# Table making moved between the blocks of stage 1, with operands split over PSUM and SBUF, in a two-stage kernel

## The edit

The setup keeps only what stage 1 needs (`batch_t`, `w2hi`, `w2lo`). VectorE's table work becomes a generator, `tables`, of which some steps run in each block of stage 1: a block adds 1.0 us of room, a step takes its estimated length from it. Many intermediates lie in PSUM, so that an operation has one operand there and one in SBUF. The square root on ScalarE gives way to an integer start and three Newton steps on VectorE. The power table on GpSimd is seeded with the square roots, so that the later weighting of it falls away. For blocks 56 to 89 VectorE makes the time mask and GpSimd the power table. ScalarE's sines and tanh come at block 19, TensorE's transposes at blocks 8 and 50, its products at block 108, and GpSimd's first two sets of stage 2 matrices at block 124. The parameter loads are reordered over two queues, and `D` is added to the first tap in a store of its own.

```diff
+        TURN_1, WAVES, TURN_2, PRODUCTS = 8, 19, 50, 108
+        TABLES, LEVELS, TAPS, STATES = TURN_2 + 6, TURN_2 + 40, PRODUCTS + 2, B * NBLK - 4
+        def pool_masks(n):
+            return min(n, TABLES) + max(0, n - LEVELS)
+        def vector_masks(n):
+            return n - pool_masks(n)
+        def mask_of(eng, n, u):
+            return eng.tensor_scalar(tmask[u % 4][:, :], time_row[:, u % NBLK * BLK:(u % NBLK + 1) * BLK],
+                                     batch_col[u // NBLK][:, 1:2], None, ALU.is_lt)
...
         @block.gpsimd
...
+            def power_table():
+                pool.wait_ge(l_seeded, 1)
...
+                    for dst, a, b, op in ((re, top_re, top_im, ALU.subtract), (im, top_im, top_re, ALU.add)):
+                        link(pool.tensor_tensor(tmp[0][:, t, :], re[:, low, :], a, ALU.mult), False)
+                        if m > 1:
+                            yield
+                        link(pool.tensor_tensor(tmp[1][:, t, :], im[:, low, :], b, ALU.mult))
...
             def blocks_pool(i):
                 for u in range(BPI * NBLK):
                     n = i * BPI * NBLK + u
-                    time_mask(n, u)
+                    if pool_masks(n + 1) > pool_masks(n):
+                        time_mask(n, u)
+                    if n >= TABLES:
+                        next(table, None)
+                    if n == STATES:
+                        pool.wait_ge(x1_ready, 1)
+                        powers(pool, 0, 0)
+                        step_matrices(pool, 0, 0)
+                        powers(pool, 1, 1)
                     if n >= 2:
                         add_x((n - 2) // (BPI * NBLK), (u - 2) % (BPI * NBLK))
...
-            pool.wait_ge(tables_ready, 1)
-            powers(pool, 0, 0)
-            step_matrices(pool, 0, 0)
-            powers(pool, 1, 1)
...
         @block.scalar
...
+            def seed_waves():
+                act.wait_ge(waves_in, 1)
+                act.activation(hs[4], hs[2], ACT.Sin, scale=TWO_PI).then_inc(waves, 1)
+                act.activation(hs[5], hs[2], ACT.Sin, scale=TWO_PI / 2).then_inc(waves, 1)
+                act.activation(seed_im[:, :, :], seed_im[:, :, :], ACT.Sin, scale=TWO_PI).then_inc(waves, 1)
+                act.activation(seed_re[:, :, :], seed_re[:, :, :], ACT.Sin, scale=TWO_PI).then_inc(waves, 1)
+                act.activation(hp[6], par[:, RHO, 0, :], ACT.Tanh, scale=-0.5).then_inc(waves, 1)
+                act.activation(turns_ps, seed[:, :, :], ACT.Tanh, scale=-0.5).then_inc(waves, 1)
...
+                    if n == WAVES:
+                        seed_waves()
...
         @block.vector
...
-            dve.wait_ge(l_ready, 1)
-            x_table(link, dve, slice(0, 16), slice(0, XCH), tmp, to_pe)
-            dve.wait_ge(to_pe, 4)
-            dve.wait_ge(x1_ready, 1)
-            weighted(link, dve, slice(0, CH), tmp)
+            dve.wait_ge(bias_made, 1)
+            copy(batch_t[:, :, 2:4], bias_ps.rearrange("p (c b) -> p b c", c=2))
             dve.drain().then_inc(batch_ready, 1)
...
+            def tables():
+                SMALL, WIDE = 0.2, 0.7
+                n_, q_, r_ = ex[0], ex[1], ex_r[:, :]
...
+                for a in range(2):
+                    ts(par[:, F, a, :], aim[:, :], dt, ALU.mult, 1.0 / (2 * math.pi), ALU.mult, waits=False)
+                    ts(par[:, RHO, a, :], ar, dt, ALU.mult)
+                    yield 2 * SMALL
...
+                yield from until(TURN_1 + 1)
+                dve.wait_ge(rows1_turned, 1)
...
+                yield from until(WAVES + 1)
+                dve.wait_ge(waves, 6)
...
+                def root(o, x):
+                    safe, y, t = (m[:, :] for m in root_t)
+                    ts(safe, x, TINY, ALU.max)
+                    yield SMALL
+                    copy(t, safe.bitcast(I32))
+                    yield SMALL
+                    ts(root_i[:, :], t, 0.5, ALU.mult, float(0x1FBD1DF5), ALU.add)
+                    yield SMALL
+                    last = root_i[:, :].bitcast(F32)
+                    for k in range(3):
+                        link(dve.reciprocal(hp[4], last))
+                        yield SMALL
+                        tt(hp[4], hp[4], x, ALU.mult)
+                        yield SMALL
+                        tt(hp[4], hp[4], last, ALU.add)
+                        yield SMALL
+                        ts(o if k == 2 else y, hp[4], 0.5, ALU.mult)
+                        yield SMALL
+                        last = y
...
+                def seed_levels():
+                    dve.wait_ge(rows2_turned, 1)
+                    copy(l_re[:, 0, :], par_ps[ROOT_RE], waits=False)
+                    copy(l_im[:, 0, :], par_ps[ROOT_IM], waits=False)
+                    dve.drain().then_inc(l_seeded, 1)
...
+                for at in range(0, 16, 4):
+                    rows = slice(at, at + 4)
+                    tt(spare_ps, l_re[:, rows, :], row(ALPHA), ALU.mult, waits=False)
+                    yield WIDE
+                    tt(tmp[1], l_im[:, rows, :], row(BETA), ALU.mult)
+                    yield WIDE
+                    tt(x1[:, rows, :], spare_ps, tmp[1], ALU.add)
+                    yield WIDE
...
             def blocks(i):
...
                         mask_block(n - 2, (u - 2) % (BPI * NBLK))
-                    if i == 0 and u >= NBLK:
-                        kernel_taps(u - NBLK)
+                    now[0] = n
+                    room[0] += 1.0
+                    if vector_masks(n + 1) > vector_masks(n):
+                        time_mask(n, u)
+                        room[0] -= 0.55
+                    while room[0] > 0:
+                        spent = next(steps_, None)
+                        if spent is None:
+                            room[0] = 0
+                        else:
+                            room[0] -= spent
+            steps_, room = tables(), [0]
...
         @block.tensor
...
-            pe.wait_ge(l_ready, 1)
-            keep_clock(bank[5][:, 0:2 * CH], w2hi[:, :, :].rearrange("p a c -> p (a c)"), 40)
-            pe.wait_ge(x1_ready, 1)
...
                     hidden(i, n, u)
-                    if n == 1:
+                    if n == TURN_1:
+                        pe.wait_ge(consts, 1)
+                        pe.wait_ge(par1_ready, 1)
+                        turn_rows(bank[7][:, 2 * CH:4 * CH], (F, RHO), rows1_turned)
+                    if n == TURN_2:
+                        pe.wait_ge(par2_ready, 1)
+                        turn_rows(bank[6], (ALPHA, BETA, ROOT_RE, ROOT_IM), rows2_turned)
+                    if n == PRODUCTS:
                         kernel_products()
```

More of the change, by code:

```diff
@@ L85, in session_and_state_space_layer @@
         w2lo = sb("w2lo", [P, 2, CH], BF16)
-        ex = [sb(f"ex{i}", [P, MODES + 1]) for i in range(4)]
+        ex_r = sb("ex_r", [P, MODES + 1])
+        ex_y = sb("ex_y", [P, MODES + 1])
+        hs = [sb(f"hs{i}", [P, MODES])[:, :] for i in range(12)]
         ex_i = sb("ex_i", [P, MODES + 1], I32)
-        hv = [sb(f"hv{i}", [P, MODES]) for i in range(12)]
+        root_t = [sb(f"root_t{i}", [P, MODES]) for i in range(3)]
+        root_i = sb("root_i", [P, MODES], I32)
         par = sb("par", [P, NPAR, 2, MODES])
-        par_t = sb("par_t", [P, NPAR, CH])
         l_re = sb("l_re", [P, 16, CH])
@@ L101, in session_and_state_space_layer @@
         seed_im = sb("seed_im", [P, NPOW, CH])
-        seed_t = [sb(f"seed_t{i}", [P, NPOW, CH]) for i in range(2)]
+        whole_t = sb("whole_t", [P, NPOW, CH])
         turn_t = sb("turn_t", [P, CH, 4])
@@ L148, in session_and_state_space_layer @@
         mid_ps = [bank[4], bank[5]]
+        ex = [bank[6][:, k * (MODES + 1):(k + 1) * (MODES + 1)] for k in range(2)]
+        hp = {k: bank[6][:, at * MODES:(at + 1) * MODES] for at, k in enumerate((3, 4, 1, 2, 8, 9, 10, 11))}
+        hp.update({k: bank[7][:, at * MODES:(at + 1) * MODES] for at, k in enumerate((5, 6, 7))})
+        turns_ps = bank[6][:, CH:4 * CH].rearrange("p (k h) -> p k h", h=CH)
+        rows_ps = bank[7][:, 2 * CH:4 * CH].rearrange("p (k h) -> p k h", h=CH)
+        par_ps = {k: bank[6][:, at * CH:(at + 1) * CH] for at, k in enumerate((ALPHA, BETA, ROOT_RE, ROOT_IM))}
+        bias_ps = bank[7][:, 0:2 * B]
+        taps_ps = bank[7]
+        spare_ps = bank[7][:, :].rearrange("p (r h) -> p r h", h=CH)
         up_ps = bank[0]
@@ L178, in session_and_state_space_layer @@
         mask_ready = sem("mask_ready")
+        mask_made = sem("mask_made")
         hid_ready = sem("hid_ready")
@@ L230, in w_count @@
             return (b - s) * (16 // BPI) + 16
[L232 to L238, removed]
         def powers(eng, j, q):
@@ L314, in load_weights @@
                              ).then_inc(w_loaded[s], 16)
[L316 to L319, removed]
+            load_block(0, 0, 0)
+            sp.wait_ge(sid_in, 16)
+            load_weights(0, 0)
+            for q in range(1, NBLK):
+                load_block(0, 0, q)
```

(196 more changed lines are left out.)

402 lines of the change are left out of this document (281 added, 121 removed).

## What the kernel has to compute

```python
h = jnp.einsum('bct,bch->bht', xm, W_sess[session_ids]) + b[:, :, None]
h = jax.nn.gelu(h, approximate=False)
x = x + (jnp.einsum('bht,hs->bst', h, W2) + b2[None, :, None]) * tmask
...
dt = jnp.exp(log_dt)
A = -jnp.exp(log_A_real) + 1j * A_imag
dtA = A * dt[:, None]
Ct = Cc * (jnp.exp(dtA) - 1.0) / A
P = dtA[:, :, None] * jnp.arange(length, dtype=jnp.float32)
K = 2.0 * jnp.einsum('hn,hnl->hl', Ct, jnp.exp(P)).real
y = irfft(rfft(u, n=2*L) * rfft(K, n=2*L))[..., :L] + u * D[:, None]
x = x + y * mask
```

## Baseline

| | |
|---|---|
| time, median of 3 runs | 1061.97 us (1058.77 to 1062.93) |
| time of the profiled execution | 1058.46 us |
| its span | 1056.7 us |
| TensorE busy | 937.6 us (89%) |
| GpSimd busy | 873.5 us (83%) |
| VectorE busy | 644.9 us (61%) |
| ScalarE busy | 441.9 us (42%) |
| granted TensorE clock, mean | 0.973 |

### One profiled run, no edit

One profiled execution on the slowest core, in us unless ns is written; L12 is line 12 of the kernel. 1 busy time (PEld: TensorE's weight loads), 2 busy tenths in 40 slices (PEclk: granted clock), 3 DMA queues, 4 the chain that ended last, 5 costly groups with the idle time before them and its releaser, 6 DMA issues.

```text
span 1056.7 us, 19714 instructions
## 1 busy us (share of the span) xinstructions
PE 937.6 (89%) x6192; PEld 668.7 (63%) x6218; DVE 644.9 (61%) x1087; ACT 441.9 (42%) x657; POOL 873.5 (83%) x701
## 2 busy tenths in 40 slices
PE   0020999999999999999799999999999999999997
PEld 0020644444444444444489899899998899899886
DVE  7999266666666666666355555555565555555554
ACT  2000488888888888888122222222222222222220
POOL 3901289999999999999879898999999899899984
PEclk9985799999999999999899999999999999999999
DMA  3000056666656666667736656665666556665664
GB/s 101 0 0 0 9 172 181 195 177 188 192 178 193 182 183 195 176 193 139 199 79 165 156 154 161 164 163 153 157 162 171 153 150 165 156 172 153 158 161 110
DMA packets 109987, 156.23 MB, mean 148 GB/s; under 512 B 15346, under 2 KB 52602, under 8 KB 109946
## 3 DMA queue, kind: packets, MB, share of 16 engines
q1 hardware_dynamic: 109946, 155.73, 54.0%
HBM read 88.39 MB, written 67.30 MB: 147 GB/s over the span
## 4 chain that ended last, share of the span: by engine, by line
PE 35%; POOL 30%; issue 13%; DVE 12%; ACT 5%; DMA 2%; POOLq 2%; SPq 1%; DVEq 0%; ACTq 0%
PE hid_ps L944 17%; POOL g L478 7%; POOL etmp L244 7%; POOL etmp L246 7%; POOL steps L256 5%; PE bank L953 4%; PE bank L954 4%; PE bank L952 3%; DVE g_lo L824 3%; POOL e L249 3%; ACT g_hi L553 2%; ACT hid_ps L549 2%; DVE hv L608 2%; DMA x_in<-mid_scratch 1%; PE hid_ps L1028 1%
## 5 line engine op out<-in xcount | busy, mean ns | idle before, releaser
L944 PE MATMUL hid_ps<-x_in,w_mask 128*128 128x512 f32 x512 | 244.7, 601 | 40.8 <-ACT w_mask L531 39.8
L824 DVE TENSOR_TENSOR g_lo<-hid_ps,g_hi 128x1024 bf16<-128x1024 f32 x128 | 156.7, 1224 | 158.5 <-ACT g_hi L553 155.2
L456 POOL TENSOR_SCALAR tmask<-time_row,batch_col 128x512 f32<-128x512 f32 x128 | 200.6, 1568 | 20.5 <-ACT batch_col L524 20.5
L565 ACT ACTIVATE u_hi<-hid_ps 128x512 bf16<-128x512 f32 x128 | 76.4, 597 | 334.1 <-PE hid_ps L986 334.1
L478 POOL TENSOR_TENSOR g<-mid_m,x_in 128x512 f32<-128x512 f32 x128 | 162.3, 1268 | 55.0 <-DVE mid_m L863 54.8
L549 ACT ACTIVATE hid_ps<-hid_ps,batch_col 128x512 f32<-128x512 f32 x256 | 169.2, 662 | 75.8 <-PE hid_ps L944 74.5
L445 POOL TENSOR_TENSOR mid_out<-mid_m,x_in 128x512 f32<-128x512 f32 x128 | 162.2, 1268 | 45.1 <-DVE mid_m L816 45.0
L944 PEld LDWEIGHTS hid_ps<-x_in,w_mask 128*128 128x128 f32 x512 | 98.5, 193 | 123.2 <-issue 105.3
L1028 PE MATMUL hid_ps<-s,steps 128*128 128x32 f32 (+1 forms) x1024 | 159.7, 279 | 1.5 <-DVE s L847 1.4
L1028 PEld LDWEIGHTS hid_ps<-s,steps 128*128 128x128 f32 x1024 | 134.0, 191 | 19.7 <-DVE s L847 14.5
L847 DVE TENSOR_SCALAR s<-hid_ps,flip 128x64 f32<-128x64 f32 (+1 forms) x320 | 106.1, 332 | 64.4 <-PE hid_ps L975 48.8
(11 more groups left out here) (155 smaller groups left out, 1427.9 us busy)
## 6 DMA issues: line engine op xcount, KB each, us to landing
x_in<-in_x_dram SPq DMA_DIRECT2D x128, 256.0 KB, 3.5
mid_scratch<-mid_out SPq DMA_DIRECT2D x64, 512.0 KB, 4.4
x_in<-mid_scratch SPq DMA_DIRECT2D x64, 512.0 KB, 4.4
out_dram<-g SPq DMA_DIRECT2D x256, 128.0 KB, 2.0
mid_out<-kernel_scratch SPq DMA_DIRECT2D x64, 256.0 KB, 4.7
w_raw<-in_L_cond_W_sess_dram SPq DMA_DIRECT2D x32, 128.0 KB, 3.5
w_raw<-in_L_cond_W_dram SPq DMA_DIRECT2D x1, 128.0 KB
kernel_scratch<-taps_half SPq DMA_DIRECT2D x8, 16.0 KB, 7.9
```

Of the source, the lines that this page charges most:

```text
L456: pool.tensor_scalar(tmask[u % 4][:, :], time_row[:, cols], batch_col[u // NBLK][:, 1:2], None, ALU.is_lt).then_inc(mask_ready, 1)
L824: dve.tensor_tensor(g_lo[u % 4][:, :, :], hid_ps[u % 2][:, :, :], g_hi[u % 4][:, :, :], ALU.subtract).then_inc(g_low, 1)
L944: pe.matmul(o, w_mask[s][:, cols], x_in[s][:, q * BLK:(q + 1) * BLK], start=True, stop=True).then_inc(hid_ready, 1)
```

## On the chip

New time over old: 0.9296, so faster.

The changed kernel takes 986.07 us (983.11 to 988.66, four runs) against 1060.5 us; the ratio is 0.9296, 95% interval 0.9259 to 0.9333.

A forecast was written before the change was run, and what follows sets the result against it. The prediction took the setup as wholly on the path and stage 1 as bound by TensorE. Its terms, 1062 - 96 + 5 + 2 + 7 + 10 = 990, were rounded down to 986 us, range 966 to 1006.

The forecast's parts named there:

- The start comes 96 us earlier: Setup before stage 1: the first block matmul can start at about 10 us instead of 106.36, minus 96 us.
- ScalarE's function tables at block 19 cost TensorE 5 us: Block 19 of stage 1: three table loads of 1.28 us and six small activations on ScalarE, plus 5 us on TensorE.
- The transposes add 2 us: TensorE's transposes, moved into the blocks of stage 1, lengthen the time by 2 us.
- GpSimd's matrices at block 124 push back the last sums by 7 us: End of stage 1: 9 us of first matrices on GpSimd delay last sums and stage 2's first transposes, plus 7 us.
- VectorE overruns by 10 us: Stage 1 blocks: VectorE's room nearly filled; masks, scalings and copies within SBUF still slowed beside GpSimd, plus 10 us.
- Rounded down by 4 us for the slack of the buffers: Whole kernel: the sum of 990 us was lowered to 986 because the buffers give some slack.
- The rival: a split that doesn't help, about 1160 us: Stage 1: PSUM operands don't help, some 250 table operations take 1.3 us each, about 1160 us; chance of slower 0.03.

## Afterwards

### Why the prediction was right

The main cause of the outcome is that some 97 us of setup, nearly all of it table making, stood ahead of stage 1, and that most of this work now runs beside stage 1: the first block matmul starts at 9.79 us, before the change at 106.36. Up to the first transpose of stage 2, 24.3 us of this are lost again, and in the profiled executions 1.3 us in stage 2, so that the span is 71.0 us shorter. What lets VectorE do the moved work there at so small a price is the operand in PSUM: with all those intermediates put back into SBUF, and nothing else changed, the kernel took 1035.8 us, where the changed kernel's ratios give 981 to 983, and the blocks of stage 1 took 53 us longer.

Point by point:

- *The start comes 96 us earlier.* It came 96.6 us earlier. The setup was wholly on the path, since ScalarE's first weights waited for VectorE's last table. That the work is only moved, not removed, was not quite so: 13.6 of these us were a weighting of the power table that falls away, and 4.2 come from the new order of the loads and of VectorE's first operations.
- *ScalarE's function tables at block 19 cost TensorE 5 us.* By 5.9 us the blocks there were longer than undisturbed ones of 3.01 us; with copies in place of the sines and tanh they lost 0.3. The price is the three loads of 1.28 us and what followed from them, not the activations: TensorE stood still for 3.94 us, and behind that its granted clock was 0.50 from 82.0 to 85.3 us, where four matmuls took 3.62 us instead of 1.88. The forecast did not name the clock. The Trainium skill ("ScalarE: Activation LUTs", section What ACT_TABLE_LOAD costs) puts a switch at a load of about 1283 ns and a drain of about 1380 ns. The trace agrees on the load, 1.28 us; it shows no drain, as the first load begins 0.02 us behind the last copy's end and the second 0.02 us behind the last sine's.
- *The transposes add 2 us.* At most 0.7 us: 0.2 in the block of the first ones and 0.4 in that of the second. I charged them in full; mis-sized, and small.
- *GpSimd's matrices at block 124 push back the last sums by 7 us.* The sums came 8.0 us later. With the matrices put back behind the sums the first transpose came 7.8 us earlier and the time fell by 4.9 us on one chip (983.04 to 978.14 us). This part of the change is a loss.
- *VectorE overruns by 10 us.* The blocks with square roots lost 7.5 us, those from 90 to 108 2.3 and the taps' 0.6, 10.3 in all. The size was right, and the reason in the main. I named masks, scalings and copies within SBUF. The 34 masks cost nothing: in their blocks GpSimd has the lighter power table, and a mask took 0.48 us. The rest of the reason holds: in blocks 34 to 46, where VectorE was never idle for more than 0.14 us, eight operations within SBUF (scalings, casts and a copy among them) took 0.43 to 1.27 us each, 8.2 us together, where 64 elements take 0.23 without a wait; that is some 6.4 us of waiting. I did not foresee that the seven reciprocals there take 0.59 us from start to next start and are charged 0.2, some 2.7 us more than their charge.
- *Rounded down by 4 us for the slack of the buffers.* No measured term shows this slack: the four losses come to 24 to 25 us, as charged before the rounding. The terms as measured give 71 us off the span; the medians differ by 74.4. That the time is 986.07 where 986 was forecast is luck to within some 5 us: the ratio from another chip, 0.9318, gives 988 for a kernel before of 1060.5, and stage 2 alone took 539.9 us in one execution of the changed kernel and 534.1 in another, with 10.2 and 3.4 us at half clock.
- *The rival: a split that doesn't help, about 1160 us.* Without the split the kernel took 1035.8 us. The rival had the right mechanism for GpSimd's sums but charged a full wait to each of 250 operations. In that kernel 226 of the 242 table operations lay within SBUF; 81 of them were issued during a GpSimd sum with at least 0.25 us of it left, and 75 of these ended no earlier than the sum. GpSimd's masks held only 7 of 67 to their end.

On the wait itself: a VectorE operation within SBUF that was issued behind a GpSimd sum ended with it in nearly all cases, reciprocals apart, and a 64-wide one with an operand in PSUM did not notice it (at most 0.23 us in the changed kernel, reciprocals apart). A mask is milder: a 64-wide multiply within SBUF issued 0.11 us into a mask of 1.56 us took 0.66 us and ended about half way through. The Trainium skill ("SBUF — State Buffer", section Who interferes with whom) says that an instruction with two SBUF inputs contends with a GpSimd instruction that reads SBUF, while one with at most one SBUF input, outside the two-port modes, does not. Beside the sums the traces agree: 1.27 us against 0.23 us for 64 elements. Casts, copies and scalings, with one SBUF input, waited too, and no run shows in which mode they ran.

### What to carry to other kernels

A setup that holds up a stage bound by another engine can be fed into that stage step by step, if the time it needs per block fits the engine's idle time there; count it with the durations that operations have beside the other engines, not alone. Where GpSimd runs sums of two SBUF tiles as here, give each VectorE operation one operand in PSUM. Work moved in front of the last steps of a stage, on the engine that ends that stage, delays the next one by nearly its full length (9.0 us of work made the transposes 7.8 us later), and should go behind them unless something waits for it. A stop of TensorE can cost more than its length: here 3.94 us of standing still were followed by matmuls at half clock that cost 1.7 us more.

### What was not expected of the hardware

- The wait on a GpSimd sum does not depend on the VectorE operation's size: in the changed kernel a subtraction on 128x1 elements took 1.07 us and a scaling of 128x2 took 1.28 us, both issued during a sum, where other operations on one column took 0.14 to 0.16.
- A GpSimd mask mostly holds VectorE only in its first half: with the tables in SBUF, operations on 64 or 65 columns within SBUF, reciprocals apart, issued 0.1 to 0.3 us into a mask of some 1.56 us, ended 0.73 to 0.80 us into it in 14 of 15 cases, and of the 67 of any size issued with at least 0.25 us of a mask left 7 were held to its end.
- A reciprocal within SBUF did not wait: with the tables in SBUF it took 0.55 us beside a sum of 1.27 us that had begun 0.05 us before it, as long as with its result in PSUM.
- VectorE can also be first: in blocks 56 to 89 its mask ran in 0.48 us, and GpSimd's sums, issued during it, took 1.39 us (the median of 34) instead of 1.27.
